# Two of four token pairs sorted by expert for the mixture, on eight cores

## The chip, the cores and the metric

One Trainium2 chip, 8 cores, one program on all of them with different data. The metric is the device time of the slowest core in microseconds. Each core has five engines with queues of their own: PE (TensorE, matmul), DVE (VectorE), ACT (ScalarE), POOL (GpSimd) and SP (SyncE, transfers). They meet only at semaphores.

## What is computed

Four residual steps on x of 2 x 1024 tokens of 256 features, all in float32. The second is a mixture of two experts: a gate picks one for each token.

```python
x = x + linear_attention(layernorm(x)) @ w_proj.T + b_proj
s = softmax(layernorm(x) @ Wg.T);  e = argmax(s)            # one of two experts
out0 = gelu(n @ W0a.T + b0a) @ W0b.T + b0b                  # n = layernorm(x), hidden 512
out1 = relu(n @ W1a.T + b1a) @ W1b.T + b1b
x = x + where(e == 0, out0, out1)
x = x + attention(layernorm(x))                             # 16 heads, over features
x = x + gelu(n @ ternary(w1).T + b1) @ ternary(w2).T + b2   # hidden 1024
```

## The kernel before, in words

Each core works on one batch row of 1024 tokens: 8 tiles of 128, called t, in 4 pairs p of 256 tokens. The first two steps are done for all 1024 tokens on each of the 4 cores of a batch row, since the third needs sums over all tokens; a core's own 2 tiles (pair 0) alone are stored. The second attention uses the tokens only in such sums: the gram matrix of the normalised rows (G), their product with Wo's rows (RW), and a column sum.

Products take a float32 operand as a high part and a low part (`_h`, `_l` or `h`, `l`; ACT rounds the high part, DVE or POOL subtracts it), and three of the four part products are added: high with high, high with low, low with high.

Nothing is scheduled at run time. For each engine a written order (PE_ORDER, ACT_ORDER, DVE_ORDER, POOL_ORDER) lists stages; each block walks its order and waits on semaphores. The stages that the text speaks of, on PE unless said otherwise:

- `OT.p`, `pr.p`: turn of the attention's rows of pair p, and the projection; DVE adds it to x (`pr.p`, line 759).
- `S.k.p`, `N.k.p`: statistics of a layer norm k on DVE (line 691) and the power and shift on POOL (492 to 500); the normalised rows xn on ACT (382) or DVE (385). `T.k.p`: the turn of xn by the identity (959); ACT takes the high part (554), DVE the low one (706).
- `H.u.f`: visit u is one of two groups of 512 tokens with one of two experts, f one of 4 blocks of 128 hidden columns: 6 products of 512 columns into one bank (the first two blocks in halves of 256). ACT applies gelu or relu twice, to a rounded copy and to the bank (594, 595), DVE subtracts (`lH`, 359).
- `Y.u.q`: the second product of the visit for pair q of the group, 24 products of 256 columns; DVE adds them under the mask (793). There are 4 visits, so 8 pieces Y.
- `mk.p`: the mask of a pair on DVE from xn and the difference of the gate's rows (767 to 773); `mb.p`: the masked bias.
- `G.p`, `RW.p`: gram products and products with Wo of a pair; `kb.i`, `s`, `t`, `U`, `o`: the attention; `vt`: the turn of Wv; `ws`, `fs`: two small products for sums over Wo and over |w1|, |w2|; `wf`: the fold of Wo on POOL (394 to 399); `ft.j`: the ternary weights on DVE (889, 891); `h3`, `y3`: the last step; `heat.j`: products of ones, whose result nobody reads (938).

Of the kernel before, what the change touches and what calls it, by code (L numbers as in the profile page):

```python
# [9 lines left out]
F32R = mybir.dt.float32r  # L10

# [1289 lines left out]
```

## Time and profile before

| | |
|---|---|
| median of 3 runs | 136.68 us (136.66 to 136.89) |
| profiled execution: first to last instruction of the slowest core | 134.9 us |
| spans of the 8 cores | 133.7 to 134.9 us, granted clock 0.996 to 1.000 |
| busy: PE, DVE, ACT, POOL | 129.5, 99.0, 77.4, 65.3 us |
| matrix products | 835 |

The span leaves out what the launch does ahead of the first instruction and behind the last; no other time of the profiled execution is given. PE's busy time counts overlapping products once, so its pace is read from the distance between starts.

### The profile page before, as it was taken

The page shows a single profiled execution, that of the slowest core. Times are in us where ns is not written, and L with a number is a line of the kernel's source. Part 1 is how long each engine was busy: PE and PEld are TensorE (multiplying, and loading weights), DVE is VectorE, ACT ScalarE, POOL GpSimd, SP SyncE. Part 2 cuts the span into 40 slices and gives each one's busy share as a digit, 9 for nine tenths or more (in the row PEclk, how much of TensorE's full clock was granted, in tenths as well). Part 3 has the DMA queues.
Part 4 walks back from the last instruction along what each step waited for, and adds up shares of the span by engine and source line. Part 5 has one row for each costly group of instructions (what it writes and reads, how often), then busy time and mean ns, then how long its engine had stood idle before and what let it go on. Part 6 is the DMA issues. An engine that isn't in the chain of part 4 may idle for free.

```text
span 134.9 us, 2471 instructions; the slowest of 8 cores (133.7 to 134.9 us)
## 1 busy us (share of the span) xinstructions
PE 129.5 (96%) x835; PEld 116.6 (86%) x835; DVE 99.0 (73%) x246; ACT 77.4 (57%) x147; POOL 65.3 (48%) x74
## 2 busy tenths in 40 slices
PE   6989999999999999999999999999999999998991
PEld 4769999998887989898979989999898888986990
DVE  2039999799875979655399998668398689986672
ACT  0075999985696499579913649905811047502720
POOL 4001278898679991399902079198980000015000
PEclk9999999999999999999999999999999999999999
DMA  4999999920003979600000000000000000000002
GB/s 121 240 300 260 291 348 265 325 92 5 0 2 78 287 278 291 239 1 0 0 5 0 2 0 0 5 0 0 0 0 0 5 0 0 0 0 5 5 0 78
DMA packets 3037, 11.91 MB, mean 88 GB/s; under 512 B 336, under 2 KB 848, under 8 KB 2384
## 3 DMA queue, kind: packets, MB, share of 16 engines
q1 hardware_dynamic: 3024, 11.74, 28.8%
q8 instruction: 7, 0.11, 0.3%
q14 instruction: 6, 0.05, 0.2%
HBM read 11.48 MB, written 0.26 MB: 87 GB/s over the span
## 4 chain that ended last, share of the span: by engine, by line
PE 79%; DVE 8%; DMA 6%; issue 2%; POOL 1%; ACT 1%; DVEq 0%; SPq 0%; ACTq 0%; POOLq 0%
PE ps L923 63%; PE ps L914 10%; DMA x<-in_x 6%; PE ps L959 3%; DVE den L747 1%; PE ps L1004 1%; DVE den L750 1%; DVE qk L407 1%; POOL rstd L492 1%; PE ps L938 1%; DVE stats L691 1%; DVE Q L416 1%; PE ps L1181 1%; PE ps L1100 1%; DVE rden L751 1%
## 5 line engine op out<-in xcount | busy, mean ns | idle before, releaser
L492 POOL TENSOR_TENSOR rstd<-mv,mhalf 128x2 f32<-128x2 f32 (+1 forms) x14 | 10.0, 713 | 43.5 <-DVE mv L697 43.5
L594 ACT ACTIVATE hh<-ps,cols 128x512 fp32r<-128x512 f32 x16 | 11.3, 707 | 10.1 <-PE ps L923 10.1
L518 POOL TENSOR_TENSOR x<-x,rowc 128x512 f32<-128x512 f32 x10 | 12.9, 1300 | 7.4 <-ACT xn L382 4.8
L691 DVE BATCH_NORM_STATS2 stats<-x 128x6 f32<-128x256 f32 x26 | 9.8, 416 | 7.1 <-DMA x<-in_x 6.8
L359 DVE TENSOR_TENSOR hl<-ps,hh 128x512 fp32r<-128x512 f32 x16 | 10.9, 688 | 5.3 <-ACT ps L595 5.0
L382 ACT ACTIVATE xn<-x,shift,rstd 128x256 f32<-128x256 f32 x14 | 7.6, 594 | 5.8 <-POOL shift L500 5.8
L595 ACT ACTIVATE ps<-ps,cols 128x512 f32<-128x512 f32 x16 | 10.9, 681 | 0.0
L554 ACT ACTIVATE xTh<-ps 128x512 fp32r<-128x512 f32 (+1 forms) x10 | 5.2, 558 | 8.4 <-PE ps L959 8.4
L938 PE MATMUL ps<-ones 128*128 128x512 f32 x25 | 8.5, 484 | 1.3 <-DVE ones L669 1.3
L706 DVE TENSOR_TENSOR xTl<-ps,xTh 128x512 fp32r<-128x512 f32 (+1 forms) x10 | 6.2, 632 | 3.6 <-ACT xTh L554 3.6
L793 DVE SCALAR_TENSOR_TENSOR x<-ps,mask,x 128x256 f32<-128x256 f32 x16 | 7.0, 477 | 2.5 <-PE ps L923 2.4
L923 PE MATMUL ps<-w0b_h,hh 128*128 128x256 f32 x32 | 8.2, 288 | 0.0
L348 POOL TENSOR_TENSOR xrl<-xn,xrh 128x512 fp32r<-128x512 f32 x5 | 6.0, 1203 | 4.5 <-ACT xrh L562 4.5
L923 PE MATMUL ps<-w1b_l,hh 128*128 128x256 f32 x32 | 8.0, 283 | 0.0
L923 PE MATMUL ps<-w1b_h,hh 128*128 128x256 f32 x32 | 8.0, 283 | 0.0
L923 PE MATMUL ps<-w0b_l,hh 128*128 128x256 f32 x32 | 8.0, 283 | 0.0
L335 POOL TENSOR_TENSOR wo_l<-wo_raw,wo_h 128x1024 fp32r<-128x1024 f32 x3 | 7.6, 2557 | 0.0
L914 PE MATMUL ps<-M,O 128*128 128x256 f32 x32 | 7.5, 382 | 0.1
L938 PEld LDWEIGHTS ps<-ones 128*128 128x128 f32 x25 | 5.5, 227 | 2.4 <-DVE ones L669 1.3
L914 PEld LDWEIGHTS ps<-M,O 128*128 128x128 f32 x32 | 5.8, 190 | 1.0 <-DVE M L739 0.3
L923 PE MATMUL ps<-wo_h,xrh 128*128 128x512 f32 x16 | 6.5, 404 | 0.0
L923 PE MATMUL ps<-wo_h,xrl 128*128 128x512 f32 x16 | 6.3, 395 | 0.0
(210 smaller groups left out, 416.9 us busy)
## 6 DMA issues: line engine op xcount, KB each, us to landing
wo_raw<-in_wo SPq DMA_DIRECT2D x1, 2048.0 KB, 10.0
x<-in_x SPq DMA_DIRECT2D x1, 1024.0 KB, 7.5
rowc<-in_rows SPq DMA_DIRECT2D x1, 1024.0 KB, 15.3
f1raw<-in_f SPq DMA_DIRECT2D x1, 1024.0 KB, 18.5
...
w0b_raw<-in_w0b SPq DMA_DIRECT2D x1, 512.0 KB, 10.9
...
```

The lines of the kernel that those rows point to most:

```text
L335: eng.tensor_tensor(wl["wo"][:, ts, :], raw["wo"][:, ts, :], f32(wh["wo"][:, ts, :]), ALU.subtract).then_inc(w_lo[k], 1)
L359: eng.tensor_tensor(hl[u % 2][:, f, :], ps[:, 2 + i % HB, :], f32(hh[u % 2][:, f, :]), ALU.subtract).then_inc(h_lo[f], 1)
L382: last = eng.activation(xn[:, slot(k, p), i, :], x[:, t, :], ACT.Identity, bias=shift[:, n % 4, i:i + 1], scale=rstd[:, n % 4, i:i + 1])
L492: nc.gpsimd.tensor_tensor(rstd[:, n % 4, 0:w], mv[:, n % 4, 0:w, 1], mhalf[:, 0:w], ALU.pow).then_inc(rstd_ready, 1)
L518: nc.gpsimd.tensor_tensor(xs, xs, bias.to_broadcast([P, 2, C]), ALU.add).then_inc(biased, 1)
L594: nc.scalar.activation(hh[e][:, f, :], bank, func, bias=bias)
L595: nc.scalar.activation(bank, bank, func, bias=bias).then_inc(h_act, 1)
L691: last = nc.vector.bn_stats(stats[:, n % 8, i, 0:6], x[:, t, :])
L793: last = nc.vector.scalar_tensor_tensor(x[:, t + i, :], ps[:, q, i * C:(i + 1) * C], mask[:, t + i, u % 2:u % 2 + 1], x[:, t + i, :], ALU. ...
L914: last = mm(dst, a, b, start=(i == 0), stop=(i == len(terms) - 1))
L923: ins = mm(dst, a, b, start=first and i == 0, stop=last and i == len(terms) - 1)
L938: mm(ps[:, 1 if at[0] in (6, 7, 8) else 0, :], ones[:], ones[:].rearrange("p (a n) -> p a n", a=1).to_broadcast([P, 4, P]), start=True, st ...
```

## The change

The gate is found for pairs 2 and 3 as soon as their x is there, from x itself and the gate's row less its mean. Ranks by a product with a triangle of ones (`rk`), plus counts, give each of these 512 tokens a slot: those of expert 0 from the front, those of expert 1 from the back. POOL scatters their rows of 259 numbers (features, token number, two masks) to device memory (`sc`), SP loads them back in order into `xe`, and POOL gathers the rows of Wo that belong to them (`gw`). Then the first 256 slots need expert 0 or a border, the last 256 expert 1 or a border: visits 4 and 6 are pair 2 with expert 0 and pair 3 with expert 1, and visit 5 is the pair that holds the border with its other expert. Which one that is (`tot`, `tn`) is read into registers on PE, ACT and DVE (`ld`); its first weights are copied (`wd`), its second ones addressed by the register, and both functions are applied, the second overwriting the first where it counts. Pairs 0 and 1 are done with both experts as before. A visit is now 256 tokens: two halves H.u.h of 12 products of 256 columns, and one Y.u of 24. There are seven.

All four orders are new. The load of wk's table stands at the copy of wk on ACT before and after. The diff, cut to its core (of the orders, one line):

```diff
-UNITS = 2 * NG
+W = 2 * P
+DENSE = 2
+DT = 2 * DENSE
+SORTED = PAIRS - DENSE
+RT = 2 * SORTED
+ROW = C + 3
+ID, MASK = C, C + 1
+UNITS = 7
+UNIT_PAIR = (0, 0, 1, 1, 2, None, 3)
+UNIT_EXPERT = (0, 1, 0, 1, 0, None, 1)
+CHOSEN = (5,)
+PAIR_DONE = (2, 4, 6, 7)
...
-vk q.3 M OT.1 pr.0 OT.2 pr.1 OT.3 pr.2 pr.3 T.1.0 T.1.1 H.0.0.0 H.0.1.0 H.0.0.1 H.0.1.1 H.0.2 H.0.3 H.1.0 Y.0.0 H.1.1
+OT.0 q.3 M OT.1 pr.0 OT.2 pr.1 OT.3 pr.2 T.1.0 pr.3 rk.2 H.0.0 H.0.1 rk.3 H.1.0 T.1.1 H.1.1 Y.0 H.2.0 fs vt.0 H.2.1
...
+        def rows_of(k, t):
+
+            return x[:, t, :] if k == 0 or t < DT else xe[:, t - DT, 0:C]
...
+        def expert_of(u, turn_):
+
+            return 1 - turn_[u - CHOSEN[0]]
...
+        def chosen_turns(eng):
+
+            eng.wait_ge(slot_ready, SORTED + 1)
+            return (eng.value_load(turns[0:1, 0:1], min_val=0, max_val=1),)
...
+        def low_hidden(eng, u, h):
+
+            wait(eng, y_filled, u - 1)
+            eng.wait_ge(h_act, 2 * u + h + 1)
+            fs = slice(2 * h, 2 * h + 2)
+            if u in CHOSEN:
+                value = hidden[:, h * 2 * W:(h + 1) * 2 * W].rearrange("p (f n) -> p f n", f=2)
+                eng.scalar_tensor_tensor(hh[u % 2][:, fs, :], value, 1.0, value, ALU.mult, ALU.max).then_inc(h_hi, 1)
...
+        def choose_weights(eng, u, part, turn_):
...
+            src = (first_h, first_l)[part][:, bass.ds(expert_of(u, turn_), 1), :]
+            dst = (wd_h, wd_l)[part][u][:].rearrange("p (a n) -> p a n", a=1)
...
-            sp.dma_start(raw["wo"][:], wo).then_inc(wo_in, 16)
-            for k, src in (("k", qk), ("q", qq), ("v", qv)):
+            load("v", qv)
+            sp.dma_start(raw["wo"][:, 0:DT, :], wo[:, 0:DT, :]).then_inc(wo_in[DENSE - 1], 16)
+            sp.wait_ge(scattered, 16 * RT)
+            for g in range(SORTED):
+                rows_g = sorted_rows[g * W:(g + 1) * W, :].rearrange("(p i) c -> p (i c)", i=2)
+                sp.dma_start(xe[:, 2 * g:2 * g + 2, :].rearrange("p i c -> p (i c)"), rows_g).then_inc(routed_in[g], 16)
+            for k, src in (("k", qk), ("q", qq)):
...
+                elif kind == "sc":
+
+                    p, = at
+                    pool.wait_ge(tables_set, 3)
+                    pool.wait_ge(slot_ready, p - DENSE + 1)
...
+                    for t in (2 * p - DT, 2 * p - DT + 1):
+                        nc.gpsimd.indirect_dma_start(sorted_rows, bass.IndirectOffsetOnAxis(ap=slot_of[:, t:t + 1], axis=0),
+                                                     xe[:, t, :], None).then_inc(scattered, 16)
+                elif kind == "gw":
+
+                    p, = at
+                    pool.wait_ge(pr_filled, PAIRS)
+                    pool.wait_ge(routed_in[p - DENSE], 16)
+                    for t in (2 * p, 2 * p + 1):
+                        nc.gpsimd.indirect_dma_start(
+                            raw["wo"][:, t, :], None, wo.rearrange("p t c -> (p t) c"),
+                            bass.IndirectOffsetOnAxis(ap=xe[:, t - DT, ID:ID + 1].bitcast(I32), axis=0)).then_inc(wo_in[p], 16)
...
+                    if u in CHOSEN:
+                        biases_ = {f: biases_of(u, f, act_turns) for f in banks}
+                        for f, bank in banks.items():
+                            last = nc.scalar.activation(hidden[:, f * W:(f + 1) * W], bank, ACT.Relu, bias=biases_[f])
...
+                elif kind == "gd":
+
+                    dve.wait_ge(tables_set, 3)
+                    nc.vector.tensor_copy(behind[:], behind_i[:])
+                    dve.wait_ge(gate_diff, 1)
+                    link(nc.vector.reduce_sum(gate_mean[:], row["g0"], AX.X))
+                    link(nc.vector.tensor_scalar(gate_mean[:], gate_mean[:], 1.0 / C, None, ALU.mult))
+                    link(nc.vector.tensor_scalar(row["g0"], row["g0"], gate_mean[:, 0:1], None, ALU.subtract))
...
-                    dve.wait_ge(gate_diff, 1)
-                    dve.wait_ge(xn_ready, norm(1, p) + 1)
+                    dve.wait_ge(x1_added, place_of(p) + 1)
...
+                    nc.vector.scalar_tensor_tensor(chosen[:, q, 1:3], logit[:, ts], 0.0, onesf[:, 0:2], ALU.is_ge,
+                                                   ALU.mult).then_inc(chosen_set, 1)
+                    nc.vector.scalar_tensor_tensor(back[:, rs_], logit[:, ts], 0.0, behind[:, rs_], ALU.is_lt,
+                                                   ALU.mult)
...
+                elif kind == "rk":
+
+                    q = at[0] - DENSE + 1
...
+                    terms = [(tri[:], chosen[:, q, 1:3]), (ones[:], chosen[:, q, 0:2])]
+                    if q > 1:
+                        terms.append((ones[:], chosen[:, q - 1, 3:4].to_broadcast([P, 2])))
+                    product(ps[:, 1, 2 * q:2 * q + 2], terms).then_inc(rank_filled, 1)
```

How it moves instructions, first on PE between the last projections and the first visit. Before:

```order
L959 MATMUL ps<-identity,Q 128x128 x4
L914 MATMUL ps<-M,O 128x256 x4
L959 MATMUL ps<-identity,Q 128x128 x4
L914 MATMUL ps<-M,O 128x256 x8
L959 MATMUL ps<-identity,xn 128x128 x8
L923 MATMUL ps<-xTh,w0a_h 128x256 x2
L923 MATMUL ps<-xTh,w0a_l 128x256 x2
L923 MATMUL ps<-xTl,w0a_h 128x256 x2
L923 MATMUL ps<-xTh,w0a_h 128x256 x2
L923 MATMUL ps<-xTh,w0a_l 128x256 x2
```

Now:

```order
L1153 MATMUL ps<-identity,Q 128x128 x4
L1106 MATMUL ps<-M,O 128x256 x4
L1153 MATMUL ps<-identity,xn 128x128 x4
L1106 MATMUL ps<-M,O 128x256 x4
L1106 MATMUL ps<-chosen,tri 128x2
L1106 MATMUL ps<-chosen,ones 128x2
L1115 MATMUL ps<-xTh,first_h 128x256 x2
L1115 MATMUL ps<-xTh,first_l 128x256 x2
L1115 MATMUL ps<-xTl,first_h 128x256 x2
```

Two turns of xn stood ahead of H; now one stands between the last two projections, and the ranks of pair 2 (the products with `tri`, the triangle) stand ahead of H. The other turn comes inside H.1.

Second, POOL from the split of w1a on (`sorted_rows` is the array in device memory, `slot_of` the slots). Now:

```order
L417 TENSOR_TENSOR first_l<-w1a_raw,first_h 128x512 [waits weight_w1a_hi]
L602 DMA sorted_rows<-xe,slot_of 512x259 [waits mask_ready,x1_added,slot_ready,routing_tables_set]
L602 DMA sorted_rows<-xe,slot_of 512x259
L602 DMA sorted_rows<-xe,slot_of 512x259 [waits mask_ready,x1_added,slot_ready,routing_tables_set]
L602 DMA sorted_rows<-xe,slot_of 512x259
L645 TENSOR_TENSOR x<-x,rowc 128x512 [waits mask_ready,xn_ready,rows_loaded]
L417 TENSOR_TENSOR second_l<-w1b_raw,second_h 128x512 [waits weight_w1b_hi] x2
L610 DMA wo_raw<-in_wo,xe 128x512 [waits routed0_loaded,proj_filled]
L610 DMA wo_raw<-in_wo,xe 128x512
L617 TENSOR_TENSOR rstd<-mv,mhalf 128x2 [waits var_ready]
L620 TENSOR_SCALAR shift<-mv 128x2
L625 TENSOR_TENSOR shift<-shift,rstd 128x2 [waits nmean_ready,rstd_ready]
```

Before, the row behind the split of w1a was the power of `S.1.2`:

```order
L343 TENSOR_TENSOR w1a_l<-w1a_raw,w1a_h 128x512 [waits weight_w1a_hi]
L492 TENSOR_TENSOR rstd<-mv,mhalf 128x2 [waits var_ready]
L495 TENSOR_SCALAR shift<-mv 128x2
L500 TENSOR_TENSOR shift<-shift,rstd 128x2 [waits nmean_ready,rstd_ready]
L492 TENSOR_TENSOR rstd<-mv,mhalf 128x2 [waits var_ready]
L495 TENSOR_SCALAR shift<-mv 128x2
```

Four scatters, an addition, two splits and two gathers stand ahead of the statistics of pair 2, and two more gathers behind those of pair 3.

Third, PE behind the gram products. Before, with the end of RW.1 (the products with `wo_h`, `wo_l`) ahead of kb.0:

```order
L923 MATMUL ps<-wo_h,xrh 128x512
L923 MATMUL ps<-wo_h,xrl 128x512
L923 MATMUL ps<-wo_h,xrh 128x512
L923 MATMUL ps<-wo_h,xrl 128x512
L923 MATMUL ps<-wo_l,xrh 128x512 x4
L923 MATMUL ps<-k_h,Gh 128x512
L923 MATMUL ps<-k_l,Gh 128x512
```

Now:

```order
L1115 MATMUL ps<-xrl,xrh 128x258
L1115 MATMUL ps<-xrh,xrl 128x258
L1115 MATMUL ps<-k_h,Gh 128x512
L1115 MATMUL ps<-k_l,Gh 128x512
L1115 MATMUL ps<-k_h,Gh 128x512
L1115 MATMUL ps<-k_l,Gh 128x512
L1115 MATMUL ps<-k_h,Gl 128x512 x2
L1115 MATMUL ps<-k_h,Gh 128x512
```

The gram products (`xrl,xrh`) are followed at once by those with `Gh`, the evacuated gram matrix; RW.1 comes behind s.0.

## Rows read from the trace of the kernel before

**Rows 1.** Page parts 1 and 4: busy time; the chain that ended last, by engine.

```profile
PE 129.5 (96%) x835; PEld 116.6 (86%) x835; DVE 99.0 (73%) x246; ACT 77.4 (57%) x147; POOL 65.3 (48%) x74
...
PE 79%; DVE 8%; DMA 6%; issue 2%; POOL 1%; ACT 1%; DVEq 0%; SPq 0%; ACTq 0%; POOLq 0%
```

**Rows 2.** Busy time by engine in two stretches, then granted clock, DMA share, GB/s.

```profile
43.30:91.60 48.30, 48.30 (x321) 43.80 (x320) 36.89 (x99) 31.92 (x53) 29.44 (x27) 1.00 0.26 80
91.60:120.30 28.70, 28.70 (x169) 25.33 (x168) 23.02 (x57) 11.50 (x26) 8.58 (x10) 1.00 0.00 1
```

**Rows 3.** Timeline of PE in the mixture (start us, us, engine, line, what).

```profile
44.01 0.40 PE L923 MATMUL ps<-xTh,w0a_h 128*128 128x256 f32 x2
...
46.17 0.63 PE L923 MATMUL ps<-xTh,w0a_h 128*128 128x512 f32 x2
...
50.37 0.28 PE L923 MATMUL ps<-w0b_h,hh 128*128 128x256 f32 x1
...
53.23 0.62 PE L923 MATMUL ps<-xTh,w1a_h 128*128 128x512 f32 x2
...
91.58 0.64 PE L923 MATMUL ps<-xrh 128*128 128x258 f32 x4
```

**Rows 4.** Chain in order of time (start us, us, what): other work inside the mixture.

```profile
57.59 0.87 PE ps L959 x8
...
68.40 0.86 PE ps L1100 x2
```

**Rows 5.** Timeline of POOL and DVE ahead of the mixture.

```profile
35.60 1.05 POOL L416 TENSOR_TENSOR Q<-Q,rden 128x512 f32<-128x512 f32 x1 [1.17 <-DVE rden L751]
...
38.03 0.69 DVE L759 TENSOR_TENSOR x<-ps,x 128x512 f32<-128x512 f32 x1 [0.39 <-PE ps L914]
...
42.92 0.69 DVE L706 TENSOR_TENSOR xTl<-ps,xTh 128x512 fp32r<-128x512 f32 x1 [0.30 <-ACT xTh L554]
```

**Rows 6.** Timeline of DVE: a mask, up to the operation behind it.

```profile
53.27 0.42 DVE L767 SCALAR_TENSOR_TENSOR gated<-xn,rowc 128x256 f32<-128x256 f32 x1
...
54.37 0.87 DVE L793 SCALAR_TENSOR_TENSOR x<-ps,mask,x 128x256 f32<-128x256 f32 x2
```

**Rows 7.** Timeline of SP: the shortest and the longest issue of a transfer.

```profile
41.85 0.33 SPq L447 DMA_DIRECT2D wo_raw<-in_wo  x1
...
43.17 0.99 SPq L430 DMA_DIRECT2D v_raw<-in_qv  x1
```

**Rows 8.** Timeline of POOL: two long operations on wo.

```profile
58.68 2.41 POOL L394 TENSOR_TENSOR scratch<-wo_raw 128x1024 f32<-128x1024 f32 x1
...
95.46 5.21 POOL L335 TENSOR_TENSOR wo_l<-wo_raw,wo_h 128x1024 fp32r<-128x1024 f32 x2
```

**Rows 9.** Issues of transfers: out<-in, queue, count, KB, us to landing.

```profile
out<-x SPq DMA_DIRECT2D x2, 128.0 KB, 1.8
```

**Rows 10.** Timeline of DVE: one operation, alone and beside POOL.

```profile
76.06 0.48 DVE L889 TENSOR_SCALAR scratch<-f1raw,nthr 128x512 f32<-128x512 f32 x1
...
98.34 2.62 DVE L889 TENSOR_SCALAR scratch<-f1raw,nthr 128x512 f32<-128x512 f32 x1
```

**Rows 11.** ScalarE by form: busy us, mean ns; 512 columns, table loads, 256 columns.

```profile
L595 ACT ACTIVATE ps<-ps,cols 128x512 f32<-128x512 f32 x16 | 10.9, 681 | 0.0
...
L604 ACT ACT_TABLE_LOAD x3 | 3.8, 1283 | 0.1
...
L652 ACT ACTIVATE gf<-ps,cols 128x256 f32<-128x256 f32 x8 | 3.4, 470 | 1.9 <-PE ps L923 1.5
```

**Rows 12.** Timeline of ACT: gram matrix, last turn, first gelu.

```profile
100.08 0.66 ACT L609 ACTIVATE Gh<-ps 128x256 fp32r<-128x256 f32 x2 [2.70 <-PE ps L923]
...
123.37 0.39 ACT L554 ACTIVATE xTh<-ps 128x256 fp32r<-128x256 f32 x1 [0.47 <-PE ps L959]
125.28 3.72 ACT L652 ACTIVATE gf<-ps,cols 128x256 f32<-128x256 f32 x8 [1.53 <-PE ps L923]
```

**Rows 13.** Timeline of PE: the last turn (in brackets the idle time before it).

```profile
122.92 0.41 PE L959 MATMUL ps<-identity,xn 128*128 128x128 f32 x2 [0.45 <-DVE xn L385]
```

More of the change, by code:

```diff
@@ L604, in _ @@
                     nc.scalar.activation(smax[:, 4, spare:spare + 1], onesf[:, 0:1],
-                                         {"exp": ACT.Exp, "gelu": ACT.Gelu}[name])
+                                         {"copy": ACT.Copy, "exp": ACT.Exp, "gelu": ACT.Gelu}[name])
                 elif kind == "evG":
@@ L1065, in _ @@
-                    pairs = (2 * g, 2 * g + 1)
-                    if part:
-                        pairs = (2 * g + part[0],)
-                        ts, bank = pair(pairs[0]), bank[:, part[0] * 2 * P:(part[0] + 1) * 2 * P]
-                    pe.wait_ge(w_hi[w], 1)
-                    pe.wait_ge(xT_hi, max(turn(("T", 1, p)) for p in pairs) + 1)
-                    add(bank, [(wh[w][:, c, fs], xTh[:, c, ts]) for c in range(CH)], first=True)
-                    pe.wait_ge(w_lo[w], 2)
-                    add(bank, [(wl[w][:, c, fs], xTh[:, c, ts]) for c in range(CH)])
@@ L1074, in _ @@
-                    pe.wait_ge(xT_lo, max(turned(("T", 1, p)) for p in pairs))
-                    last = add(bank, [(wh[w][:, c, fs], xTl[:, c, ts]) for c in range(CH)], last=True)
-                    if part != [0]:
-                        last.then_inc(h_filled, 1)
+                    if u in CHOSEN:
+                        pe.wait_ge(wd_ready[0], u - CHOSEN[0] + 1)
+                        last_pair = PAIRS - 1
+                        at_ = pe_turns[u - CHOSEN[0]] * W + DENSE * W
+                        ts = bass.ds(at_, W)
+                        wide = lambda m: m[u][:].rearrange("p (c f) -> p c f", c=CH)
+                        high, low = wide(wd_h), wide(wd_l)
+                    else:
+                        w, last_pair = ("w0a", "w1a")[UNIT_EXPERT[u]], UNIT_PAIR[u]
+                        ts, high, low = pair(last_pair), wh[w], wl[w]
+                        pe.wait_ge(w_hi[w], 1)
@@ new lines, in _ @@
+                    pe.wait_ge(xT_hi, turn(("T", 1, last_pair)) + 1)
+                    for f in (2 * h, 2 * h + 1):
+                        fs = slice(f * P, (f + 1) * P)
+                        bank = ps[:, 2 + 2 * (u % 2) + h, f % 2 * W:(f % 2 + 1) * W]
+                        add(bank, [(high[:, c, fs], xTh[:, c, ts]) for c in range(CH)], first=True)
+                        if u in CHOSEN:
+                            pe.wait_ge(wd_ready[1], u - CHOSEN[0] + 1)
+                        else:
+                            pe.wait_ge(w_lo[w], 2)
+                        add(bank, [(low[:, c, fs], xTh[:, c, ts]) for c in range(CH)])
+                        pe.wait_ge(xT_lo, turned(("T", 1, last_pair)))
+                        last = add(bank, [(high[:, c, fs], xTl[:, c, ts]) for c in range(CH)], last=True)
```

376 lines of the change are left out of this document (253 added, 123 removed).

## The prediction

> **What bounds the kernel now.** I read the shares first. TensorE (PE) is busy 129.5 of 134.9 us, and 79% of the chain that ended last is its own [rows 1]. Then a table by stretch: in the mixture of experts, from 43.3 to 91.6 us, PE is busy all 48.3 us, and all 28.7 us of the stretch behind it, at the full clock (1.00, that is 2.4 GHz), while DVE has 11 us to spare in the first, ACT 16 and POOL 19 [rows 2]. So time there is the number of products times their pace, and every product removed is worth its pace as long as the others keep feeding PE. The pace comes from the starts, not from the durations, which overlap: 18 products of 256 columns between 44.01 and 46.17 are 0.12 each, 18 of 512 columns between 46.17 and 50.37 are 0.233, and one piece Y of 24 products takes 53.23 - 50.37 = 2.86 [rows 3]. Between them lie a turn of two pairs (0.87), the small products ws and fs (about 1.0) and the turns of Wv, as many as the first (0.87) [rows 4]. The sum is made against the span of 134.9 us; the median of 136.68 lies 1.8 above, and I carry that over.
>
> **The visits.** Before: H is 24 products of 256 columns (2.87) and 84 of 512 (19.6), Y is 8 pieces of 2.88; together 45.5. With the other work of 2.8 that is 48.3, from an undisturbed start at 43.29 (44.01 less six products) to 91.58 [rows 3, 4]: no stall is hidden in it. After: seven visits of 24 + 24 products of 256 columns, 5.75 each, 40.25. **Gain 5.26 us**, the eighth visit less 0.5, because halves of 512 columns ran a shade better (0.233 for twice 0.12).
>
> **What the front gives back.** DVE now also centres the gate row (gd: four small operations, about 1.1) ahead of the addition of pair 1, which went at 38.03 [rows 5], and finds the mask of pair 2 (mk.2) ahead of the low part of the first turn. A mask takes 1.10 with two small operations behind the products [rows 6]; the sorted kind has five, 1.5. POOL splits half of w0a ahead of its last scaling of Q (35.60 before), which moves that to 37.0, the turn OT.3 by 0.35 and pr.2 with it. Walked forward: pr.2 leaves PE at 40.35, DVE adds it by 41.05, statistics 1.0, mk.2 1.5, low part of the turn 0.65: ready at 44.25, where it was 43.6 for pair 0 [rows 5]. The first block of H has four products (0.48) that do without it, so its undisturbed start is 43.77, **0.48 later**, and the turn of pair 1, once already done here, is still to come: **0.43**. Together +0.9.
>
> **What is added on PE.** rk.2, rk.3 and tot are six products of 2 columns; the first two stand inside the waits counted above, the rest at 0.1 each: **+0.4** with a hand-over each. The expert's number is read into a register on PE (ld) ahead of T.1.3. No such operation is in this trace. Below, it could cost nothing, if PE's sequencer is that far ahead; a wait that DVE ends left PE idle for 0.45 at the last turn [rows 13]; above, a transfer's 1.8 to landing [rows 9]. I take the middle, **+1.0**, since the read has to come back before the sequencer goes on. By the Trainium skill (DMA: Bandwidth & Descriptors, Latency and other measured facts), a tensor_load has a floor of about 0.6 us; by that the sum would be 0.4 us less; nothing in this trace shows it. Twelve register operations stand between the products of the chosen visit, at most half a product's 0.12 each: 0 to 0.7, I take **+0.4**. End of the mixture: 5.26 - 0.9 - 0.4 - 1.0 - 0.4 = **2.6 earlier, at 89.0**.
>
> **Behind the mixture.** RW.1 (12 products of 512, 2.8) stood between the gram products and kb.0 and covered the evacuation of the gram matrix, 0.66 on ACT [rows 12]. Now kb.0 follows at once: **+0.75** with the hand-over. What RW.1 covers instead, the exponentials, was covered already by RW.2 and RW.3. ft.7 and wo3's low part move into this stretch on DVE, 1.3 and 1.7; by my count DVE reaches the last addition 0.1 late. The gelu table (1.28 [rows 11]) moves from the softmax to behind the turn of T.3.1: that copy ended at 123.76 and the first gelu went at 125.28, on PE [rows 12], so table and dummy operation about fit. Four heat products less ahead of T.3.0 stand in a wait, and four behind y3 nobody waits for. The normalisation of the last pair (DVE, POOL behind a split of wo2, ACT, DVE) comes out within 0.5 us of G.3's need. For these close meetings I put **+0.4**. The load of the first table stands at the copy of wk in both programs: no term. **Sum: -2.6 + 0.75 + 0.4 = about -1.4; 136.68 - 1.4 = 135.3 us.**
>
> **The sort, costed at nothing, and its cover.** Its chain: mask, ranks, slots, four scatters on POOL, SP's two reloads behind wv and half of wo, gathers of wo (gw.2), then S.1.2. A scatter is not in this trace. Below: SP's issues, 0.33 to 0.99 [rows 7]; above: a POOL operation of 1024 columns, 2.41 [rows 8]. I take D = 1.2 for each of the eight indirect transfers, near SP's longest since they too describe and don't compute. From 44.7 (POOL free, slots there) four are out at 49.5, landed 2 later (1.8 for the stores [rows 9]), reloaded by 54.5, since the 1.5 MB ahead of them are through by then; gw.2 is out at 57. DVE comes to S.1.2 at about 57.1 (behind Y.0 and tn), POOL ends the shift at 59.3, ACT, behind a weight copy, normalises from 61.2 to 62.3, and PE wants T.1.2 at 62.95. POOL may end its gathers 3.6 later before PE waits: D up to 1.8. ACT carries 256-column operations at 0.47 each where it had 0.68 for 512 [rows 11], overlapped about 0.36 apart: 2.9 us of each visit's 5.75, which it holds, with its copies, almost without a pause from 45 to 70.
>
> **Rivals.** (1) The register read and the small waits hide behind PE's queue: 1.0 + 0.4 + 0.3 less, **133.6**. For it: in 48.3 us PE shows no gap where DVE or ACT hand over. Against: those were known in time.
> (2) ACT or DVE becomes the feeder: DVE has 11 us spare before, but the masks, statistics of two pairs and the low parts all fall between 41 and 63, and each late hand-over of H or T is PE's. Two stalls of 0.6 more: **136.5**. For it: H waited 0.3 at its first low part even before [rows 3, 5].
> (3) Slower: the sort comes late on POOL. Six indirect transfers stand ahead of the statistics of T.1.2, so PE waits 6 x (D - 1.8), the gain is gone at D = 2.03, and at POOL's 2.41 the wait is 3.7: **138.9**; at 2.2, **137.7**. For it: POOL is blocked beside DVE, as one DVE operation took 2.62 for 0.48 while POOL worked through 5.21 [rows 8, 10]. The Trainium skill (SBUF — State Buffer, SBUF: two separate sides) says that a DVE operation with the shared ports keeps GpSimd from writing descriptors. By that each transfer would wait for one DVE operation of 0.65, D = 1.85, and the time would be 135.6; nothing in this trace shows it for a scatter, but the row just named shows the lock. Against: a margin of 0.6 on a value nearer SP's.
> (4) The description's table load does nothing: it doesn't move, 0.0, inside every case.
>
> **From here to the numbers.** A measurement of this kernel tells about 0.2% (0.27 us) from no change. The forecast (134.5 to 136.0) gets 0.42; (1) with what lies below it, 0.18; (2), 136.0 to 137.1, 0.18, of which 0.06 is faster, 0.08 the same and 0.04 slower; (3) 0.22. Faster 0.66, same 0.08, slower 0.26. The predicted time is that of the likeliest case, 135.3. The range runs from 133.2, a little under (1), to 138.2, inside (3): it leaves out 0.2. Cases of both signs hold much of the chance; the forecast's own range is 134.5 to 136.0.
>
> **What would show it.** Right: PE's Y.6 ends near 89.0; the first block of H starts near 43.8; a gap of about 1 us before T.1.3 and of 0.75 before kb.0; no gap before T.1.2; scatters near 1.2 us each; the stretch from kb.0 to the last turn as long as before. Wrong: DVE idle behind the reloads, or PE waiting for T.1.2 (then 3); PE waiting for hh or hl through the visits (then 2); visits longer than 5.75, or a granted clock under 1.00, which would void the pace itself.

## The result and the profile after

| | before | after |
|---|---|---|
| median, same chip | 136.68 us | 140.22 us |
| ratio, 95% interval | | 1.0234 (1.0202 to 1.0266) |
| profiled execution, its slowest core's span | 134.9 us | 139.81 us, span 138.1 |

The change makes the kernel 2.3% slower, where the forecast was 135.3 us and the range ended at 138.2. One of the changed kernel's six executions was slow (148.92 us, a core at a granted clock of 0.82); it is in the median above, while this and every ratio below compare the fast executions alone. Page parts 1 and 4 of the changed kernel, against [rows 1]:

```profile
PE 127.2 (92%) x877; PEld 116.8 (85%) x877; DVE 102.4 (74%) x259; ACT 81.8 (59%) x173; POOL 74.0 (54%) x85
...
PE 51%; DMA 12%; POOL 12%; issue 9%; DVE 8%; ACT 6%; POOLq 1%; SPq 0%; ACTq 0%; DVEq 0%
```

PE is busy 2.3 us less, so work was removed; but only 51% of the last chain is PE's, where it was 79%. The others now hold it up. Where, a table by stretch says (us of the stretch, busy time of each engine, granted clock, DMA share, GB/s), against [rows 2]:

```profile
52.40:69.90 17.50, 16.34 (x137) 15.97 (x137) 11.46 (x28) 16.23 (x39) 11.23 (x15) 1.00 0.59 168
69.90:76.40 6.50, 4.00 (x34) 3.80 (x33) 6.46 (x6) 3.38 (x8) 6.34 (x3) 1.00 0.00 0
76.40:92.70 16.30, 16.27 (x118) 15.82 (x119) 13.35 (x33) 10.67 (x23) 9.91 (x10) 0.90 0.00 2
92.70:103.40 10.70, 9.15 (x62) 8.13 (x61) 7.45 (x16) 4.12 (x8) 7.18 (x9) 1.00 0.01 2
```

From 69.90 to 76.40 PE has 4.00 busy us of 6.50 while DVE (6.46) and POOL (6.34) both seem full, and behind it the clock is 0.90. The timeline of PE names the waits (idle time before the row, and what ended it):

```profile
53.29 0.47 PE L1115 MATMUL ps<-xTh,first_h 128*128 128x256 f32 x2 [0.68 <-ACT xTh L681]
...
57.65 0.63 PE L1412 MATMUL ps<-identity,v_raw 128*128 128x128 f32 x4 [0.48 <-DVE nthr L1072]
...
76.43 0.47 PE L1115 MATMUL ps<-xTl,wd_h 128*128 x2 [2.53 <-DVE xTl L858]
...
92.72 0.64 PE L1115 MATMUL ps<-xrh 128*128 128x258 f32 x4
...
100.95 0.72 PE L1115 MATMUL ps<-xrh 128*128 128x258 f32 x4 [0.96 <-ACT xrh L689]
...
103.41 0.47 PE L1115 MATMUL ps<-k_h,Gh 128*128 128x512 f32 x1 [0.60 <-ACT Gh L756]
```

The largest, 2.53 us at H.5.0, waits for the low part of the turn of pair 3 (`xTl`, L858). On DVE that stood behind the bias mb.1 (L971), shown here with the addition and the turn behind it:

```profile
68.56 6.22 DVE L971 SCALAR_TENSOR_TENSOR x<-rowc,mask,x 128x256 f32<-128x256 f32 x2
74.82 0.88 DVE L989 SCALAR_TENSOR_TENSOR x<-ps,mask,x 128x256 f32<-128x256 f32 x2
75.61 0.68 DVE L858 TENSOR_TENSOR xTl<-ps,xTh 128x512 fp32r<-128x512 f32 x1
```

and on POOL at the same time, the end of its biases and the fold of Wo (L491, L494):

```profile
67.16 1.30 POOL L645 TENSOR_TENSOR x<-x,rowc 128x512 f32<-128x512 f32 x1
68.42 1.19 POOL L645 TENSOR_TENSOR xe<-xe,rowc 128x512 f32<-128x512 f32 x1
69.57 2.39 POOL L491 TENSOR_TENSOR scratch<-wo_raw 128x1024 f32<-128x1024 f32 x1
72.04 4.96 POOL L494 TENSOR_TENSOR scratch<-scratch,wo_raw 128x1024 f32<-128x1024 f32 x2
```

The two operations of mb.0, of the same form, took 0.87 us; these took 6.22. The first alone took 3.70, to 72.26, just behind POOL's L491 (69.57 + 2.39 = 71.96), the second to 74.78, just behind the first of the two L494. So the first waited out not only the bias that POOL was at when it came (L645, to 69.61) but also L491, which followed without a pause; between L491 and L494, where POOL paused for 0.08, DVE got in. All eight cores show 6.21 to 6.26, and 1.7 to 2.9 us of waiting on PE. Then the clock, in stretches of 1 us:

```profile
77.40:78.40 1.00, 1.00 (x7) 1.00 (x7) 1.00 (x3) 0.50 (x2) 0.97 (x1) 0.54 0.00 0
78.40:79.40 1.00, 1.00 (x7) 1.00 (x6) 0.80 (x4) 0.88 (x3) 0.09 (x1) 0.50 0.00 0
79.40:80.40 1.00, 1.00 (x6) 1.00 (x6) 0.60 (x1) 1.00 (x2) 0.63 (x1) 0.50 0.00 0
80.40:81.40 1.00, 1.00 (x8) 1.00 (x8) 0.79 (x2) 0.97 (x3) 0.00 (x0) 0.76 0.06 16
```

PE had waited 2.53 us, resumed at 76.43, and from 77.4 was granted 1.2 GHz (0.50) for more than 3 us: 4.0 - (0.54 + 0.50 + 0.50 + 0.76) = **1.7 us** more lost. That holds for cores 0 to 4, this one among them, which had waited 2.45 to 2.93 us. Cores 6 and 7 waited 2.40 and 2.53 in the same execution and stayed at 1.00, and so did core 5 behind its 1.68: what lowers the clock after such a wait is not the length of the wait alone.

**Where the 3.2 us are.** The mixture ends at 92.72, 1.14 later than [rows 3]'s 91.58. From there to kb.0 the changed kernel takes 10.69; before it was 8.53 without RW.1 (91.58 to 102.91, less RW.1's 2.80): +2.16, of which the two waits are 0.96 and 0.60, and most of the rest the turn after each. From kb.0 to the last addition of x the changed kernel takes 31.60 (103.41 to 135.01), before it was 28.91 and RW.1's 2.80 (102.91 to 131.82): -0.11. Sum 3.2, as the spans differ.

### The profile page after: what moved, and what is told of

Same layout as the page of the kernel before. It is cut to its first block, busy times and chain, and to the rows that moved or that the text cites. A ratio compares the mean times of both kernels' runs of the same rounds, so it can differ in the third digit from the quotient of the medians.

```text
span 138.1 us, 2652 instructions; the slowest of 8 cores (135.1 to 138.1 us)
## 1 busy us (share of the span) xinstructions
PE 127.2 (92%) x877; PEld 116.8 (85%) x877; DVE 102.4 (74%) x259; ACT 81.8 (59%) x173; POOL 74.0 (54%) x85
## 4 chain that ended last, share of the span: by engine, by line
PE 51%; DMA 12%; POOL 12%; issue 9%; DVE 8%; ACT 6%; POOLq 1%; SPq 0%; ACTq 0%; DVEq 0%
PE ps L1115 33%; PE ps L1106 12%; DMA x<-in_x 5%; DMA sorted_rows<-xe,slot_of 4%; PE ps L1153 3%; POOL rstd L617 2%; ACT xn L475 2%; POOL wo_raw L610 2%; DMA xe<-sorted_rows 2%; DVE x L971 2%; POOL wo_l L409 2%; POOL xrl L422 2%; PE ps L1198 1%; PE ps L1130 1%; ACT xrh L689 1%
## 5 line engine op out<-in xcount | busy, mean ns | idle before, releaser
L1115 PE MATMUL ps<-second_h,hh 128*128 128x256 f32 (+1 forms) x56 | 14.6, 293 | 0.0
L1115 PE MATMUL ps<-second_l,hh 128*128 128x256 f32 (+1 forms) x56 | 14.0, 283 | 0.0
L740 ACT ACTIVATE hh<-ps,cols 128x256 fp32r<-128x256 f32 x24 | 11.9, 498 | 2.0 <-PE ps L1115 2.0
L645 POOL TENSOR_TENSOR x<-x,rowc 128x512 f32<-128x512 f32 x8 | 10.8, 1347 | 2.5 <-DVE xn L481 2.5
L741 ACT ACTIVATE ps<-ps,cols 128x256 f32<-128x256 f32 x24 | 11.4, 477 | 0.0
L858 DVE TENSOR_TENSOR xTl<-ps,xTh 128x512 fp32r<-128x512 f32 (+1 forms) x10 | 6.3, 633 | 6.3 <-ACT xTh L681 6.3
L1115 PEld LDWEIGHTS ps<-second_l,hh 128*128 128x128 f32 x56 | 10.7, 191 | 0.2 <-issue 0.2
L1115 PEld LDWEIGHTS ps<-second_h,hh 128*128 128x128 f32 x56 | 10.7, 191 | 0.2 <-issue 0.2
L1115 PE MATMUL ps<-xTh,first_h 128*128 128x256 f32 x48 | 10.3, 296 | 0.7 <-ACT xTh L681 0.7
L1115 PE MATMUL ps<-xTl,first_h 128*128 128x256 f32 x48 | 9.8, 284 | 0.0
L1115 PE MATMUL ps<-xTh,first_l 128*128 128x256 f32 x48 | 9.8, 285 | 0.0
L1115 PE MATMUL ps<-second_h,hl 128*128 128x256 f32 (+1 forms) x56 | 9.0, 283 | 0.0
```

Of the source, the lines that this page charges most:

```text
L645: nc.gpsimd.tensor_tensor(xs, xs, bias.to_broadcast([P, 2, C]), ALU.add).then_inc(biased, 1)
L740: nc.scalar.activation(hh[u % 2][:, f, :], bank, func, bias=biases_of(u, f, None))
L741: last = nc.scalar.activation(bank, bank, func, bias=biases_of(u, f, None))
L1115: ins = mm(dst, a, b, start=first and i == 0, stop=last and i == len(terms) - 1)
```

## The experiments

Theory after this reading: an operation of DVE that works on SBUF alone and a POOL operation that does so exclude each other, each for its whole length; the change pushed the fold of Wo, which now waits for gathered rows, from 58.7 ([rows 8]) to 69.6, on top of mb.1. The rival: mb.1 was only released late, by B.1.1 (the profile speaks against it: DVE's operation ahead of mb.1 ended at 68.50, and mb.1 started at 68.56).

**1, 2. Bias and mb.1 moved.** e1 has both lines, e2 the POOL line alone.

```diff
-POOL: lW.w1b.0 lW.w1b.1 gw.2 S.1.2 S.1.3 gw.3 B.1.2 B.1.1 B.1.3 wf
+POOL: lW.w1b.0 lW.w1b.1 B.1.1 gw.2 S.1.2 S.1.3 gw.3 B.1.2 B.1.3 wf
-DVE:  Y.1 ld T.1.2 lH.3.0 lH.3.1 mb.1 Y.2
+DVE:  Y.1 mb.1 ld T.1.2 lH.3.0 lH.3.1 Y.2
```

> The change with two moves: pair 1's bias B.1.1 goes ahead of gw.2 on POOL, and mb.1 goes right behind Y.1 on DVE, so it runs long before POOL folds Wo. Theory (mb.1 and POOL's fold hold each other up, and H.5.0 waits for it): mb.1 takes about 0.9 us for its two, the matmul engine's wait of 2.53 us at H.5.0 is gone, the granted clock stays at 1.00 behind it, Y.6 ends about 4 us sooner than its 92.72, and the time is 136.1 us (135.5 to 137.0). Rival (the matmul engine is late there for another reason, as the gathered rows of pair 3 or H.4's parts): the wait stays at over 1.5 us and the time at over 138.5.

> The change with one move: only B.1.1 goes ahead of gw.2 on POOL; mb.1 stays behind H.3's low halves on DVE. Theory (a DVE operation with two operands in SBUF and POOL's fold share a way to SBUF, whatever released them): before, mb.1 could start at about 67.5 and the fold at 69.57, so mb.1 now runs from about 67.5 if nothing else delays it; if it ends ahead of the fold, the wait is gone as in the run beside it, and if the fold also comes forward by the 1.2 us that B.1.1 takes (to 68.4), the two still meet: mb.1 over 3 us and the time 138 to 140. Rival (it was the late release by B.1.1 alone that cost the time): mb.1 at 0.9 us, wait gone, 136.1.

e1: 138.30 us, 1.0105 of before (1.0082 to 1.0128). e2: 137.88, 1.0074 (1.0056 to 1.0093). In both, the wait at H.5.0 is gone and the clock stays at 1.00. mb.1 on e1's slowest core, beside POOL's shift and power on 128x2 numbers:

```profile
63.24 0.88 DVE L971 SCALAR_TENSOR_TENSOR x<-rowc,mask,x 128x256 f32<-128x256 f32 x2 [0.20 <-DVE x L989]
```

and in e2, where the fold began at 69.94:

```profile
69.55 3.08 DVE L971 SCALAR_TENSOR_TENSOR x<-rowc,mask,x 128x256 f32<-128x256 f32 x2
```

So released in time and still lengthened, as the theory said; in e2 DVE had room for it. The eight cores of e2 separate the cause further, as mb.1 started less than 0.6 us ahead of the fold on all. On five cores its second piece, too, started ahead of the fold, by 0.04 to 0.19 us, and took 0.48; on three (0, 4 and 6) the fold's start came first or at the same moment, and the piece took 2.62 to 2.69. In e1 mb.1 met POOL's two remaining biases on cores 5 and 7: its second piece took 3.21 and 2.99 there, and PE waited 1.30 and 1.07 for the low part behind it. By the ratios only 1.8 and 2.2 us came back, not 4: the same thing happened again further down. In e1 mb.3 ran beside POOL's low parts of Wo and of xr and PE waited for the half of H.6 behind it:

```profile
87.01 2.38 DVE L971 SCALAR_TENSOR_TENSOR xe<-rowc,xe 128x256 f32<-128x256 f32 x2 [0.23 <-DVE xe L989]
```

PE waited 1.62 at Y.6. Also T.1.2 waited 1.85 in e1, since on its slowest core the reload of the sorted rows took 5.1 us.

**3. All waits attacked at once.** e1's two lines, and:

```diff
-ACT:  H.0.1 W.wo0 T.1.1 H.1.0
+ACT:  H.0.1 T.1.1 W.wo0 H.1.0
-POOL: S.2.2 lW.wo2 S.2.3 lW.k.0
+POOL: S.2.2 S.2.3 lW.wo2 lW.k.0
-PE:   G.3 kb.0 kb.1 kb.2 s.0 RW.1 s.1
+PE:   G.3 RW.1 kb.0 kb.1 kb.2 s.0 s.1
```

> The change with the two moves of the first run, and three more: W.wo0 behind T.1.1 on ACT (ACT had sat idle 2.97 us for Wo's first half ahead of T.1.1), lW.wo2 behind S.2.3 on POOL (it stood 2.41 us ahead of the variance that xrh of pair 3 needs), and RW.1 back ahead of kb.0 on TensorE. Theory: 4 us from mb.1, 0.7 from H.2.0, 1.0 from G.3, 0.6 from kb.0: 133.9 us (133.2 to 135.0), below the kernel before. Rival (each wait only hides the next one: lR.2.3 and S.2.3 on DVE set the same place): no better than the first run by over 0.7, 135.5 or more.

144.78 us, 1.0586 (1.0564 to 1.0607), the worst of all. RW.1 needs the high part `W.wo1`, which the change had put behind the gram matrix on ACT: PE waited 2.31 us for it. I had not walked that queue. And lW.wo2, moved, fell on DVE's work for the last pair: an operation of 0.75 took 2.93, the one behind it, beside k's low part, 1.75 for 0.69, and PE waited 1.56 at G.3, more than the 0.96 it was to save:

```profile
95.66 2.93 DVE L1083 SCALAR_TENSOR_TENSOR f1t<-f1raw,thr,scratch 128x512 fp32r<-128x512 f32 x1
...
95.64 2.41 POOL L409 TENSOR_TENSOR wo_l<-wo_raw,wo_h 128x1024 fp32r<-128x1024 f32 x1
```

Behind the two waits the granted clock of the slowest core was 0.66 from 100 to 110 us, 3.4 us more lost.

**4. The price of RW.1's place, on the kernel before.**

```diff
-PE: G.3 RW.1 kb.0 kb.1 kb.2 s.0 s.1
+PE: G.3 kb.0 kb.1 kb.2 s.0 RW.1 s.1
```

> The kernel before with RW.1 moved behind s.0 on TensorE, as the change has it, and nothing else. The prediction's term: kb.0 comes up about 0.9 us sooner than Gh's and waits, with RW.1's work no cover: 0.5 to 0.9 us slower than before, 137.4. Rival: RW.1's work is merely done later in a gap that is there anyway (the softmax's wait ahead of t.0), so the time is that of before, 136.7, or up to 0.4 less.

138.75 us, 1.0146 (1.0129 to 1.0163): +1.9, more than twice the term. Two waits, not one:

```profile
100.88 0.47 PE L923 MATMUL ps<-k_h,Gh 128*128 128x512 f32 x1 [0.61 <-ACT Gh L609]
...
102.58 0.73 PE L923 MATMUL ps<-k_h,Gl 128*128 128x512 f32 x2 [0.55 <-DVE Gl L804]
```

The second is [rows 10] again: `ft.2` took 2.6 us there beside POOL, and Gl stood behind it. In the changed kernel, whose POOL does less at that moment, only the first wait is there.

**5, 6. Orders that dodge.** e5, with mb.1 as in e1:

```diff
-POOL: lW.w1b.1 gw.2 S.1.2 S.1.3 gw.3 B.1.2 B.1.1 B.1.3 wf
+POOL: lW.w1b.1 B.1.1 S.1.2 S.1.3 gw.2 gw.3 B.1.2 B.1.3 wf
-POOL: S.2.2 lW.wo2 S.2.3 lW.k.0 lW.wo1 B.2.0
+POOL: S.2.2 S.2.3 lW.k.0 lW.wo1 lW.wo2 B.2.0
-DVE:  Y.4 mb.3 lH.6.1 Y.5 S.2.2 ft.0 Y.6 S.2.3 lR.2.2
+DVE:  Y.4 lH.6.1 mb.3 Y.5 S.2.2 Y.6 S.2.3 ft.0 lR.2.2
```

e6 is the same, and on SP

```diff
+            sp.wait_ge(routed_in[SORTED - 1], 16)
             for k, src in (("k", qk), ("q", qq)):
                 load(k, src)
```

> The change with orders that keep operations of DVE on SBUF out of POOL's long ones: as in the first run B.1.1 ahead of gw.2 and mb.1 behind Y.1; on POOL also S.1.2 and S.1.3 ahead of gw.2, and lW.wo2 behind lW.wo1; on DVE mb.3 behind lH.6.1 (in the first run it took 2.38 us there and Y.6 waited 1.62 for the low half behind it), and ft.0 behind S.2.3. Theory: against the first run 1.6 us from Y.6, 1 to 1.8 from T.1.2, 0.9 from G.3: 134.3 us (133.6 to 135.5), below the kernel before. Rival (POOL and DVE meet in the next place instead, as ft.1 with POOL's k_l, and the chain of pair 3's variance holds G.3 up as long): 136 to 137.5, not below before.

> As the run beside it, and SP holds the loads of k and q until the sorted rows are back. Theory (these loads, issued 0.8 us behind the reload, share its engines: it took 2.9 us in the profile after and 5.1 in the first run's slowest core): the reload takes 2 to 2.5 us on every core, and the time is 0 to 0.5 less than the run beside it, since POOL's gathers and N.1.2 come up sooner. Rival: the reload waits for other cores' transfers or its own small packets, still 2.9 to 5.1, and the time is the same.

e5: 137.77 us, 1.0051 (1.0020 to 1.0081). e6: 137.99, 1.0092 (1.0067 to 1.0118). For e6 the part on the reload held (to landing 2.8 or 2.9 us on seven cores and 3.4 on one, against 2.7 to 4.3 in e5) but brought no time. For both the rival won: the fold, now at 71.9 to 81.0, lay on the first two of the four operations of DVE for the chosen visit, whose hidden values are in SBUF, and POOL's low part of k (82.09 to 83.36) on the fourth:

```profile
77.42 2.40 DVE L432 SCALAR_TENSOR_TENSOR hh<-hidden 128x512 fp32r<-128x512 f32 x1 [0.57 <-ACT hidden L735]
79.85 1.67 DVE L439 SCALAR_TENSOR_TENSOR hl<-hidden,hh 128x512 fp32r<-128x512 f32 x1
81.45 0.68 DVE L432 SCALAR_TENSOR_TENSOR hh<-hidden 128x512 fp32r<-128x512 f32 x1
82.16 1.75 DVE L439 SCALAR_TENSOR_TENSOR hl<-hidden,hh 128x512 fp32r<-128x512 f32 x1
```

3.7 us more than four times 0.69. PE waited 2.05 at Y.6, which needs DVE's addition of Y.4, and that stood behind them. (The expectations put this wait at Y.5; Y.5 is the visit ahead of it.)

**7. The mechanism alone, on the kernel before.** The same work beside another neighbour:

```diff
-DVE: lH.1.3 lH.2.0 lH.2.1 Y.0.1 Y.1.0 mk.2 mb.2 S.2.0
+DVE: lH.1.3 mk.2 mb.2 lH.2.0 lH.2.1 Y.0.1 Y.1.0 S.2.0
```

> The kernel before with mk.2 and mb.2 moved on DVE from 69.3 to the idle stretch at 63.3 to 65.7, beside POOL's fold of Wo (61.16 to 67.4): the work is the same, only the neighbour differs. Theory: operations with two operands in SBUF wait for the end of POOL's running one: the four of mk.2 and mb.2, 1.6 us in all at 69.3, take 3 us or more here, lH.2.0 starts later than 65.72, and the time is 136.9 to 138.2. Rival (only something of the changed kernel, such as its gathers, holds mb.1): mb.2 takes 0.88 us for its two, lH.2.0 starts at 65.7, and the time is 136.7 or a little less.

136.74 us, 0.9988 (0.9970 to 1.0005). The operations do lengthen, without anything of the changed kernel (POOL's two L397 lay at 60.97 to 65.93, L399 from 66.01):

```profile
63.59 2.62 DVE L767 SCALAR_TENSOR_TENSOR gated<-xn,rowc 128x256 f32<-128x256 f32 x1
66.14 0.08 DVE L767 DVE_READ_ACCUMULATOR gated<-xn,rowc 128x1 f32 x1
66.25 1.14 DVE L772 TENSOR_SCALAR mask<-logit 128x2 f32<-128x2 f32 x1
```

The low half lH.2.0 began at 68.55 instead of 65.72, and PE waited nowhere in the mixture. So theory and rival were each half right: the collision is general, and its price here is nothing, since that half had 2.8 us to spare. mb.2, which came after the fold, took its 0.88.

**8. Half of Wo loaded behind the reload.** 

```diff
-            sp.dma_start(raw["wo"][:, 0:DT, :], wo[:, 0:DT, :]).then_inc(wo_in[DENSE - 1], 16)
             sp.wait_ge(scattered, 16 * RT)
...
+            sp.dma_start(raw["wo"][:, 0:DT, :], wo[:, 0:DT, :]).then_inc(wo_in[DENSE - 1], 16)
             for k, src in (("k", qk), ("q", qq)):
-ACT: H.0.1 W.wo0 T.1.1
+ACT: H.0.1 T.1.1
...
-ACT: H.3.1 W.wo2
+ACT: H.3.1 W.wo0 W.wo2
```

> The change with the first half of Wo (1 MB) loaded behind the reload of the sorted rows instead of ahead of the scatters, and its ACT copy W.wo0 moved from ahead of T.1.1 to ahead of W.wo2. Theory (the scatters' landing, 6.0 us, is the queue of this load and of v ahead of them): 48.60 to the reload's issue takes 2 to 3.5 us, so the reload starts at about 51.5 on most cores, and H.2.0's wait of 0.68 us is gone; N.1.2 runs sooner, yet TensorE wanted T.1.2 later than that anyway, so the time moves by under 0.7. Rival (landing is the scatters' own, row by row): the reload still starts at 53.5 to 54.7.

139.26 us (one run). SP issued the reload at 52.0 to 52.4 on all cores, against 52.6 to 54.7 before the move. H.2.0's wait is gone, which the move of W.wo0 may account for alone (it does in e10). On this profile's slowest core the last scatter goes out at 48.89, so 3.5 us passed where it had been 6.0 on that of the changed kernel: the load is a good part of the late landing, not the whole. With the rows back sooner, mb.1 and the fold parted here without any move of theirs: mb.1 took 1.74, from 66.63, beside a bias alone, since the fold waited for gathered rows until 70.17. The fold then lay on the first operations of the chosen visit (2.50 and 1.68), and PE waited 2.10 at Y.6.

**9. The fold cut into its adds.** It need not wait for all rows at once:

```diff
-POOL: lW.w1b.1 gw.2 S.1.2 S.1.3 gw.3 B.1.2 B.1.1 B.1.3 wf S.2.0 lW.k.1 S.2.1 lW.wo0
+POOL: lW.w1b.1 B.1.1 wf.0 gw.2 S.1.2 gw.3 S.1.3 wf.1 wf.2 lW.wo0 B.1.2 S.2.0 lW.k.1 B.1.3 S.2.1
-DVE:  lH.1.0 mb.0 lH.1.1 fs Y.0 tn S.1.2 S.1.3 lH.2.0 lH.2.1 Y.1
+DVE:  lH.1.0 lH.1.1 fs Y.0 tn S.1.2 S.1.3 lH.2.0 lH.2.1 mb.0 Y.1 mb.1
```

with the other moves of e6 (the end of POOL's and DVE's orders, SP's wait), and on ACT N.1.3 behind H.3.1.

> The change with POOL's fold of Wo cut into its adds, each run as soon as its rows are there: the first (dense rows) in POOL's idle stretch ahead of gw.2, the second and third behind gw.3 and S.1.3; with the moves of the two order runs before (B.1.1, mb.1, mb.3, lW.wo2, k and q held), mb.0 moved into DVE's idle 1.28 us ahead of Y.1 (so the threshold sum is there for vt), and S.1.3 and N.1.3 behind gw.3 and H.3.1. In the order run the fold lay at 71.9 to 81.0, on top of H.5's two-SBUF-operand halves (2.40, 1.67, 0.68, 1.75 us for 0.69 each), DVE came 3.7 us late and TensorE waited 2.05 at Y.5. Theory: with the fold over by about 75 those four take 0.7 each, Y.5 does not wait, vt.0 does not wait, and the time is 134.9 us (134.2 to 135.8), 1.5% below the kernel before. Rival (Wo's low parts, the biases B.1.2 and B.1.3 and k's low half meet DVE there instead, since POOL's work is the same in sum): DVE is still 2 us late, 136.3 to 137.8.

136.80 us, 0.9986 (0.9954 to 1.0019): as fast as the kernel before, not faster. The fold ended at 74.8, and the four operations went back to their size or near it:

```profile
78.06 1.05 DVE L432 SCALAR_TENSOR_TENSOR hh<-hidden 128x512 fp32r<-128x512 f32 x1 [0.57 <-ACT hidden L737]
79.14 0.69 DVE L439 SCALAR_TENSOR_TENSOR hl<-hidden,hh 128x512 fp32r<-128x512 f32 x1
80.72 0.69 DVE L432 SCALAR_TENSOR_TENSOR hh<-hidden 128x512 fp32r<-128x512 f32 x1 [0.88 <-ACT hidden L737]
81.44 0.69 DVE L439 SCALAR_TENSOR_TENSOR hl<-hidden,hh 128x512 fp32r<-128x512 f32 x1
```

Y.6's wait fell from 2.05 to 0.55. What was missing to 134.9 stood, on the slowest core, mostly at H.2.0: 1.59 us for W.wo0, behind Wo's first half. On four of the other cores H.2.0 waited for nothing and vt.1 1.67 instead.

**10 to 12. The last waits.** Each has the edits of the one before it:

```diff
-ACT: H.0.1 W.wo0 T.1.1
+ACT: H.0.1 T.1.1
...
-ACT: vt.1 N.1.2
+ACT: vt.1 W.wo0 N.1.2
```

is e10,

```diff
-PE:  H.2.0 fs vt.0 H.2.1 tot vt.1 H.3.0
+PE:  H.2.0 fs H.2.1 vt.0 tot vt.1 H.3.0
-DVE: mb.2 lH.6.0 Y.4 lH.6.1
+DVE: Y.4 lH.6.0 mb.2 lH.6.1
```

e11, and

```diff
-PE:  vt.0 tot vt.1 H.3.0 Y.1
+PE:  vt.0 tot H.3.0 vt.1 Y.1
-ACT: vt.1 W.wo0 N.1.2
+ACT: W.wo0 vt.1 N.1.2
```

e12.

> The kernel of the split fold with one more move: ACT's copy W.wo0, which stood ahead of T.1.1 and there waited for Wo's first half to land (H.2.0 waited 1.59 us for it in the slowest core of the last profile, 0.68 in the changed kernel), goes behind vt.1 into ACT's idle stretch ahead of N.1.2. Theory: H.2.0 does not wait, and the time falls by 1.2 to 1.6 on most cores, to 135.3 us (134.7 to 136.0), below the kernel before by 1% or more. Rival (what was saved ahead of T.1.1 is lost at vt.0 and T.1.2, whose inputs DVE and the reload set): 136.2 to 136.9, the same as the kernel before.

> The last kernel with two more moves. On TensorE vt.0 goes behind H.2.1: in the last profile DVE's threshold operation on 128x2 took 2.79 us for 0.17 beside POOL's first add of the fold (54.77 to 57.1), so nthr came at 57.7 and vt.0, which shares its bank, waited 1.67. On DVE Y.4's add goes ahead of lH.6.0 and mb.2, since Y.5 waited 0.55 for it. Theory: both waits go (H.2.1 covers 1.44 of the first), 1.6 to 2.2 us: 134.2 us (133.6 to 135.0), 2% below the kernel before. Rival (DVE is the bound of this stretch, and what TensorE does sooner it waits for in the next visit): 135.3 to 136.1.

> The last kernel with vt.1 behind H.3.0 on TensorE (and W.wo0 ahead of vt.1 on ACT). The wait for nthr was at vt.1, the second of the pair, not at vt.0 as I had read it: in the last profile vt.1 still waited 1.62 us, to 58.08, for the threshold operation that took 2.80 us beside POOL's first add. Theory: H.3.0's 1.4 us run in that wait, nothing behind it was due sooner, and all cores' spans fall by 1.3 to 1.6 us, to a time 1.6% to 2% below the kernel before on the same chip. Rival (DVE is the bound of the visits behind it): spans fall by under 0.5, 0.6% to 1% below the kernel before, as now.

e10: 136.13 us, 0.9966 (0.9925 to 1.0006). H.2.0 no longer waits, but vt.1 does, 1.67, by the smallest case of the collision in this study: two numbers for each partition, 0.17 us in the changed kernel, came while POOL was at a bias and waited out POOL's first add as well:

```profile
54.63 2.79 DVE L1073 TENSOR_SCALAR thr<-thr 128x2 f32<-128x2 f32 x1
...
53.77 1.28 POOL L647 TENSOR_TENSOR x<-x,rowc 128x512 f32<-128x512 f32 x1
55.03 2.36 POOL L491 TENSOR_TENSOR scratch<-wo_raw 128x1024 f32<-128x1024 f32 x1
```

The stretch from H to the gram products takes 46.3 on all eight cores, as on six of e9: what H.2.0 had waited, vt.1 now waits.

e11 changed nothing there: 1.62 at vt.1 remained, since I had moved the wrong half of the pair. It took away Y.6's 0.55, but PE then waited as long at the gram products. Its ratio is 0.9941 (0.9887 to 0.9995), from four executions only. e12: 136.14 us, **0.9957 (0.9922 to 0.9992)**; vt.1 waits no more. Of the 1.4 us expected, 0.6 arrived in the cores' spans (median over cores and runs 133.2 us, against 133.8 in e10 and 134.6 in the kernel before), and in the time nothing, as the slowest core decides it and in e12's profile that one had first waited 1.8 us for its x. The profiles show where the rest went: against e10, the stretch from H to the gram products is 1.2 to 1.4 shorter (44.9 to 45.1 for 46.3), but from there to kb.0 it is 0.72 longer (10.12 for 9.40), since POOL's low part of xr now comes too late for PE:

```profile
89.96 0.39 PE L1118 MATMUL ps<-xrl,xrh 128*128 128x258 f32 x1 [0.57 <-POOL xrl L422]
```

So the reordered kernel is about 0.4% faster than the kernel before, not the 1.6% to 2% expected of it.

## Why the prediction was wrong

**The step that failed is "The sort, costed at nothing, and its cover".** I followed its chain to the one place where PE waits for it, T.1.2, and was right there: no wait, at 63.82; from one transfer to the next D was 1.23 to 1.35, only behind the first scatter 1.74; rival 3 did not happen. But the gathers of Wo have a second reader. The fold went from 58.7, where DVE's work came out of PSUM, to 69.6, where mb.1 works in SBUF. I never asked where the fold would now run, and gave mb.1 beside it no term. That cost 2.53 us of waiting and, on five of the eight cores, 1.7 of clock.

**The rule was at hand, and put to the wrong use.** [Rows 10] showed 2.62 for 0.48, and rival 3 took it as a threat to scatters alone. A gather or scatter turned out to be the harmless neighbour, as DVE's low part of w0b, with two inputs in SBUF, shows beside the third scatter of the changed kernel:

```profile
47.56 0.68 DVE L417 TENSOR_TENSOR second_l<-w0b_raw,second_h 128x512 fp32r<-128x512 f32 x1
...
47.37 0.95 POOL L602 DMA_INDIRECT sorted_rows<-xe,slot_of  x1 [0.28 <-issue]
```

It took its 0.68 on all eight cores, and mb.1 its 0.48 a piece beside the gathers on cores 0 and 4 of e1. The Trainium skill (SBUF — State Buffer, SBUF: two separate sides) calls the pair of ports between VectorE and GpSimd "an exclusive lock", held for a whole instruction, also against a VectorE operation with two inputs in SBUF when GpSimd's reads SBUF. By that, mb.1 at 68.6 has to wait out the fold's adds; the runs agree, 6.22 for 0.87 here, and 3.08, 2.38, 2.40 and 2.62 in e2, e1, e5 and e7. They add that DVE, once waiting, is not served ahead of a POOL operation that follows without a pause (3.70 here).

The other terms:

- *Visits, -5.26:* the mechanism and size hold. On core 3 of e10 the mixture takes, from its undisturbed start, 42.76 to 89.07 = 46.31, of which 1.67 + 0.55 are waits: 44.1 of work. The prediction's own sum for it is 40.25 + 2.8 + 0.4 + 0.4 + 0.43, 44.3 without the register read.
- *Front, +0.9:* 0.8 too much. H's undisturbed start is 42.97 (43.69 less six products), not 43.77. Part of that is which core is the slowest: over the eight cores the median start moved from 42.94 to 43.09, 0.15 where I had put 0.48.
- *Register read on PE, +1.0:* nothing. T.1.3 starts at 69.97, straight behind the last product of H.4 at 69.73. The lower bound was right.
- *Landing of the scatters, 2:* I counted from the end of the last issue, 49.5. That end came at 49.75 and the reload at 54.65, so it took 4.9 (6.0 from the start of that issue), which e8 puts in part on the load ahead of it. It fell into the margin for T.1.2, yet it pushed the gathers, and so the fold.
- *H.2.0 and vt, no term:* 0.68 and 0.48. ACT sat idle 2.97 ahead of W.wo0 for Wo's first half:

```profile
51.60 1.06 ACT L658 ACTIVATE wo_h<-wo_raw 128x1024 fp32r<-128x1024 f32 x1 [2.97 <-DMA wo_raw<-in_wo]
```

- Sum for the mixture: 2.53 + 1.7 + 0.68 + 0.48 - 0.8 - 1.0 = 3.6 against the 3.7 by which 92.72 misses 89.0.
- *kb.0, +0.75:* about right here (0.60 and the turn), though e4 shows that the same move on the kernel before costs 1.9.
- *The last pair "within 0.5 us of G.3's need":* it came late by 0.96. POOL did the low part of wo2 ahead of its power, and the power itself took 1.15 where 0.7 is usual:

```profile
94.36 2.41 POOL L409 TENSOR_TENSOR wo_l<-wo_raw,wo_h 128x1024 fp32r<-128x1024 f32 x1
96.74 1.15 POOL L617 TENSOR_TENSOR rstd<-mv,mhalf 128x2 f32<-128x2 f32 x1
```

- *Rival 2* (DVE feeds late, 136.5) had the right engine, too small a price, and a wrong reason: DVE was not full of work but stood still.

**What stays open.** Which of SBUF's operands decides is not separated: operations with two SBUF inputs and TENSOR_SCALAR with one both lengthened; statistics, the reduction `den` (0.67 to 0.69 beside POOL's additions of 128x512) and operations with a PSUM input never did. What holds the scatters for the remaining 3.5 us was not tried. Nor is it shown what, besides the wait, decides whether a core's clock falls.
